# Ranking the second group of tokens earlier, and the last shared product after the block loop, in a routed feed-forward kernel

## The chip, the cores and the metric

The kernel runs on one core of a Trainium2 chip. A core has five engines that run their own instruction queues side by side and meet at semaphores: TensorE (PE, matrix products), VectorE (DVE), ScalarE (ACT), GpSimd (POOL) and SyncE (SP, which only issues transfers here). The metric is the device time of one execution in microseconds (us); lower is better.

## What is computed

The reference takes `x` (32 sequences of 64 tokens, 128 values each, 2048 tokens in all) and a context of the same shape. First it adds a causal cross attention of the normalised `x` to `x`. Then it adds a feed-forward layer with a shared expert, which every token passes, and eight routed experts, of which every token passes the two with the highest gate logits:

```python
x = x + attention(layernorm(x), ctx, ctx, w_q, w_k, w_v, causal)
n = layernorm(x).reshape(2048, 128)
shared = silu(n @ shared_w1.T) @ shared_w2.T               # 128 -> 512 -> 128
gates = softmax over the top 2 of (n @ gate_w.T), 0 for the six others
selected = sum over e of gates[:, e] * (silu(n @ w1[e].T) @ w2[e].T)
x = x + shared + selected
```

## The kernel before

The 2048 tokens are 16 tiles of 128. Four tiles make a quad (q = 0 to 3, 512 tokens), two quads make a group (g = 0, 1). Attention, the second normalisation and the choice of experts go by group; the shared expert goes by quad; the routed experts go by block.

**Routing.** DVE chooses the two experts of each token (`choose`, L924) and writes a 0/1 tile `chosen`. PE counts with it: `rank(g)` (L591) multiplies `chosen` by a triangle and by ones, which gives each token its place within its expert's rows, and `count()` (L606) gives the number of rows of each expert. DVE turns ranks into places (`assign`, L951), writes the gates (`put_gates`, L943, after a tanh on ACT, `gate_turn`, L799) and releases POOL with the semaphore `placed`. POOL then scatters the normalised rows of the group, tile by tile, into `routed` in device memory (`send`, L439): each token twice, once for its lower expert and once for its higher one. The order is: 8 low tiles of group 0, 3 high tiles of group 0, 8 low tiles of group 1, 13 high tiles. From the counts, DVE plans 39 blocks of 128 rows (`plan_blocks`, L976, semaphores `tails_known` and `blocks_known`). SP writes an empty row block behind each expert's rows and loads the blocks back (`load_block`, L339); the first blocks need fewer of the sends to have landed than the later ones (`rows_ready` 1, 2 or 3).

**The shared expert.** ACT normalises the rows of a quad (`normalise`, L762), PE transposes them (`transpose_x2n`, L579), ACT copies them out (`evacuate_x2nT`). `up(q, c0, c1)` (L614) makes the pieces c0 to c1 of the hidden layer, one product of 128 x 512 each, into two PSUM banks by turns; `hidden(q, c0, c1)` (L773) on ACT applies silu to each piece and writes it to `h_sb`, which holds two quads. `down(q)` (L628) makes 16 products of 128 x 128 from it, into one of two banks of `wide_ps`, and `add_shared(q)` (L1005) on DVE adds the result to x2 in `acc`. In the trace each of these products shows as two matmuls and two weight loads, so a `down` is 32 matmuls.

**The blocks.** For each of the 39 blocks PE transposes its rows (`turn_rows`, L685), makes the hidden layer with the expert's w1 (`block_up`, its products at L695), and the result with w2 (`block_down`, L699); ACT applies silu in between, DVE copies rows and weights and scales the result by the gate, and POOL scatters it to `picked`. After the loop SP loads `picked` back, first what the lower experts gave, then the higher; DVE adds both to `acc` (`add_results`, L964) and SP stores the quads.

**The order around the change** is written out by hand for every engine, and each engine works strictly in that order. On PE, after the attention of group 1:

```python
up(1, 0, 2); down(0); up(1, 2, HC); down(1)
transpose_x2n(1, 0); transpose_x2n(1, 1)
up(2, 0, 2); rank(1); count(); up(2, 2, HC)
up(3, 0, 2); down(2); up(3, 2, HC); down(3)
```

On ACT, `hidden(1, 0, HC)` stands before `normalise(1, 0)` and `normalise(1, 1)`, and `gate_turn(1)` between the pieces of `hidden(2)`. On DVE, `assign(1)`, `put_gates(1)`, `plan_blocks()`, `copy_rows(1)` come first, then the four `add_shared`, then the blocks.

Of the kernel before, what the change touches and what calls it, by code (L numbers as in the profile page):

```python
# [23 lines left out]
P = 128  # L24
# [26 lines left out]
def build(nc, acts, w_small, w1_cols, w2_cols, out_rows, routed, picked):  # L51
    QUADS, _, _, QW = acts.shape
    QT = QW // P
# [17 lines left out]
    with ExitStack() as ctx:  # L71
# [134 lines left out]
        ps_x2nT = ps_pT  # L206
        ps_s, ps_small, ps_route = (banks[1], banks[2]), banks[2], banks[3]
        ps_v = (wide_ps[:, 0, :], wide_ps[:, 1, :], wide_ps[:, 2, :], banks[1][:], banks[2][:], banks[1][:])
        ps_up, ps_y = (banks[1], banks[2]), (wide_ps[:, 0, :], wide_ps[:, 1, :])
        ps_xg, ps_hT = banks[0], (banks[1], banks[2], banks[4])  # L210
        ps_yb = tuple(wide_ps[:, k, :] for k in range(3))
        RANKS = TILES * NE
# [265 lines left out]
        def _(pe):  # L478
# [127 lines left out]
            def count():  # L606

                pe.wait_ge(o_read, GROUPS)

                for t in range(TILES):  # L610
                    last = mm(ps_count[:, 0:NE], ones_b[:], chosen[:, t, :], start=(t == 0), stop=(t == TILES - 1))
                last.then_inc(count_psum, 1)

            def up(q, c0, c1):  # L614

                if q == 0 and c0 == 0:
                    pe.wait_ge(ld_shared, 32)
                    pe.wait_ge(v_sbuf, 3 * GROUPS)
                if c0 == 0:
                    pe.wait_ge(x2nT_done, q + 1)  # L620
                for c in range(c0, c1):
                    n = q * HC + c
                    if n >= 2:
                        pe.wait_ge(h_sbuf, n - 1)
                    mm(ps_up[n % 2][:], w1_sb[:, NE, c * P:(c + 1) * P], x2nT[:, q * QW:(q + 1) * QW],  # L625
                       start=True, stop=True).then_inc(h_psum, 1)

            def down(q):  # L628

                pe.wait_ge(h_sbuf, HC * (q + 1))  # L630
                if q >= 2:
                    pe.wait_ge(acc_done, q - 1)
                elif q == 0:
                    pe.wait_ge(x2_done, 3 * GROUPS)
                    pe.wait_ge(o_read, GROUPS)
                for i in range(QT):
                    for c in range(HC):
                        last = mm(ps_y[q % 2][:, i * D:(i + 1) * D], h_sb[:, q % 2, c, i * P:(i + 1) * P],  # L638
                                  w2_sb[:, NE, c, :], start=(c == 0), stop=(c == HC - 1))
                last.then_inc(y_psum, 1)  # L640

# [26 lines left out]
            up(0, 2, HC)  # L668
            up(1, 0, 2)
            down(0)  # L670
            up(1, 2, HC)
            down(1)
            transpose_x2n(1, 0)
            transpose_x2n(1, 1)
            up(2, 0, 2)
            rank(1)
            count()
            up(2, 2, HC)
            up(3, 0, 2)
            down(2)  # L680
            up(3, 2, HC)
            down(3)


            def turn_rows(b, turn, u):  # L685
# [13 lines left out]
            def block_down(b, turn, u):  # L699
                e = pe.value_load(block_expert[0:1, bass.ds(b, 1)], min_val=0, max_val=NE)  # L700
                pe.wait_ge(hT_done, b + 1)
                if isinstance(b, int) and b == 0:
                    pe.wait_ge(acc_done, QUADS)
                if not (isinstance(turn, int) and turn == 0):
                    pe.wait_ge(yb_ready, b - U + 1)
                for c in range(HC):
                    last = mm(ps_yb[u][:, 0:D], hT[:, u, c * P:(c + 1) * P],  # L707
                              w2_sb[:, bass.ds(e, 1), c, :].rearrange("p a d -> p (a d)"),
                              start=(c == 0), stop=(c == HC - 1))
                last.then_inc(yb_psum, 1)  # L710

            pe.wait_ge(blocks_known, 1)
            pe.wait_ge(ld_experts, 32)
            turn_rows(0, 0, 0)
            turn_rows(1, 0, 1)
            block_up(0, 0)
# [7 lines left out]
                block_down(b, turn, u)  # L724

            all_turns(pe, block)

        @block.scalar
        def _(act):
# [38 lines left out]
            def evacuate_x2nT(g, q):  # L768
                n = QG * g + q
                act.wait_ge(x2nT_psum, n + 1)  # L770
                A(x2nT[:, n * QW:(n + 1) * QW], ps_x2nT[q][:], ACT.Copy).then_inc(x2nT_done, 1)  # L771
# [38 lines left out]
            hidden(0, 0, 2)  # L810
            evacuate_x2nT(0, 1)
            hidden(0, 2, HC)
            hidden(1, 0, HC)
            normalise(1, 0)
            normalise(1, 1)
            evacuate_x2nT(1, 0)
            evacuate_x2nT(1, 1)
            hidden(2, 0, 2)
            gate_turn(1)
            hidden(2, 2, HC)  # L820
            hidden(3, 0, HC)

            def block_hidden(b, turn, u):
# [6 lines left out]
        def _(dve):  # L830
# [174 lines left out]
            def add_shared(q):  # L1005
                dve.wait_ge(y_psum, q + 1)
                tiles = slice(q * QT, (q + 1) * QT)
                V.tensor_tensor(acc[:, tiles, :], ps_y[q % 2][:].rearrange("p (i d) -> p i d", i=QT), x2[:, tiles, :],  # L1008
                                ALU.add).then_inc(acc_done, 1)

            V.memset(probs[:], 0.0).then_inc(probs_clear, 1)
# [26 lines left out]
            put_gates(1)  # L1038
            plan_blocks()
            copy_rows(1)  # L1040
            for q in range(QUADS):
                add_shared(q)
            dve.wait_ge(blocks_known, 1)
            dve.wait_ge(ld_experts, 32)
# [34 lines left out]

            all_turns(dve, block, peeled=PEELED + 1)  # L1080
            result(BLOCKS - 1, TURNS - 1, U - 1)
            for q in range(QUADS):
                last = add_results(0, q)
            link(last)
            for q in range(QUADS):
                add_results(1, q).then_inc(high_added, 1)

# [37 lines left out]
```

## Time and profile before

| | |
|---|---|
| median of 3 runs | 190.24 us (184.79 to 190.52) |
| the profiled execution | 185.19 us |
| its span, first to last instruction | 183.3 us |
| its mean granted TensorE clock, as a share of full speed | 0.900 |
| PE busy | 139.1 us, 76% of the span |
| DVE, POOL, ACT busy | 86.7, 80.7 and 54.5 us |

The profile is one execution. A busy engine is one that executes; waits, branches and the issuing of transfers are not counted. The page also follows the chain of work that ended last back from the last instruction, and gives its shares by engine and by line. In the timelines a row is: start in us from the span's start, duration, engine, line, operation, what it writes and reads, how many instructions were merged into the row, and in brackets how long the engine had been idle before it and what ended that. "Issue" there is time in which the engine waited for nothing that the profile shows. Ends of matmuls are modelled; their starts are recorded.

### The profile page before, as it was taken

How to read it: one execution, taken by the hardware profiler on the slowest of the kernel's cores; microseconds unless marked ns; L12 is line 12 of the kernel's file. 1: busy time of each engine (PE TensorE's matmuls, PEld its weight loads, DVE VectorE, ACT ScalarE, POOL GpSimd, SP SyncE). 2: the span in 40 equal slices, each digit the busy share in tenths (PEclk: the TensorE clock that was granted, in tenths of full speed). 3: DMA queues.
4: the chain of work that ended last, by engine and by line, in shares of the span. 5: the costliest groups of instructions: out<-in, count | busy, mean ns of one | idle time of the engine just before them, and what ended most of it. 6: DMA issues, size and time to landing. Idle time of an engine off the chain costs nothing.

```text
span 183.3 us, 4140 instructions
## 1 busy us (share of the span) xinstructions
PE 139.1 (76%) x1085; PEld 123.8 (68%) x1086; DVE 86.7 (47%) x397; ACT 54.5 (30%) x101; POOL 80.7 (44%) x107
## 2 busy tenths in 40 slices
PE   6999976984899194000769999999999999999000
PEld 6678963471864191000759999999999999999000
DVE  5567989981007900000144645555455554643633
ACT  2239487520835100000203232322323233232000
POOL 6344054774004777782001454554555545455400
PEclk9999998899699969655599999999999999999955
DMA  5999950111001232120001112222222122213676
GB/s 183 332 377 334 424 232 15 62 47 44 0 5 31 89 103 76 58 75 30 15 0 48 43 46 75 68 60 75 58 61 72 48 85 58 85 45 110 195 214 244
DMA packets 16877, 19.35 MB, mean 106 GB/s; under 512 B 2515, under 2 KB 13782, under 8 KB 16608
## 3 DMA queue, kind: packets, MB, share of 16 engines
q1 hardware_dynamic: 14592, 14.93, 25.4%
q0 software_dynamic: 2272, 4.27, 7.1%
q8 instruction: 5, 0.08, 0.2%
q14 instruction: 8, 0.07, 0.1%
HBM read 12.86 MB, written 6.78 MB: 107 GB/s over the span
## 4 chain that ended last, share of the span: by engine, by line
PE 63%; another core or an unknown queue 19%; DMA 4%; ACT 4%; DVE 4%; issue 2%; POOL 2%; SPq 1%; DVEq 0%; POOLq 0%; ACTq 0%
PE bank L695 19%; PE wide_ps L707 19%; PE bank L625 6%; PE wide_ps L638 6%; PE bank L499 2%; DMA acts_sb<-picked 2%; PE bank L689 2%; ACT h_sb L778 2%; PE bank L485 2%; DMA picked<-y_sb,goes_to 2%; DVE x L884 1%; PE bank L549 1%; PE bank L587 1%; PE wide_ps L513 1%
## 5 line engine op out<-in xcount | busy, mean ns | idle before, releaser
L446 POOL DMA_INDIRECT routed<-sent,place x32 | 31.4, 982 | 25.9 <-DVE sent L948 16.8
L695 PE MATMUL bank<-xgT,w_blk 128*128 128x128 f32 x312 | 41.3, 275 | 0.1
L707 PE MATMUL wide_ps<-w_sb,hT 128*128 x312 | 41.2, 275 | 0.0
L825 ACT ACTIVATE hT<-bank 128x512 f32<-128x512 f32 x39 | 23.3, 597 | 57.2 <-PE bank L695 57.2
L638 PE MATMUL wide_ps<-w_sb,h_sb 128*128 128x128 f32 x128 | 20.4, 334 | 24.8 <-ACT h_sb L778 20.5
L638 PEld LDWEIGHTS wide_ps<-w_sb,h_sb 128*128 128x128 f32 x128 | 19.7, 247 | 28.1 <-ACT h_sb L778 22.2
L695 PEld LDWEIGHTS bank<-xgT,w_blk 128*128 128x128 f32 x312 | 37.9, 192 | 0.3 <-DVE goes_to L1055 0.3
L707 PEld LDWEIGHTS wide_ps<-w_sb,hT 128*128 128x128 f32 x312 | 38.0, 192 | 0.1
L474 POOL DMA_INDIRECT picked<-y_sb,goes_to x24 | 23.6, 983 | 21.2 <-DVE y_sb L1065 20.9
L468 POOL DMA_INDIRECT picked<-y_early,goes_to x15 | 14.8, 983 | 27.2 <-DVE y_early L1061 24.6
L778 ACT ACTIVATE h_sb<-bank 128x512 f32<-128x512 f32 x16 | 9.3, 596 | 39.5 <-remote 34.0
L1065 DVE TENSOR_SCALAR y_sb<-wide_ps,row_gate 128x128 f32<-128x128 f32 x24 | 8.4, 351 | 21.8 <-PE wide_ps L707 21.0
L625 PE MATMUL bank<-x2nT,w_sb 128*128 128x512 f32 x32 | 16.6, 649 | 1.0 <-ACT x2nT L771 1.0
L1008 DVE TENSOR_TENSOR acc<-wide_ps,x 128x512 f32<-128x512 f32 x4 | 2.7, 681 | 29.1 <-remote 22.9
L1052 DVE COPY w_blk<-w_sb 128x512 f32 x39 | 16.3, 417 | 0.0
L689 PE MATMUL bank<-ident,xg 128*128 128x128 f32 x39 | 10.7, 273 | 1.4 <-DVE xgT L1051 1.4
L1061 DVE TENSOR_SCALAR y_early<-wide_ps,row_gate 128x128 f32<-128x128 f32 x15 | 5.3, 351 | 13.6 <-PE wide_ps L707 11.8
L1051 DVE COPY xgT<-bank 128x128 f32<-128x128 f32 x39 | 11.0, 281 | 0.9 <-PE bank L689 0.5
L625 PEld LDWEIGHTS bank<-x2nT,w_sb 128*128 128x128 f32 x32 | 5.8, 203 | 7.1 <-issue 6.1
L968 DVE TENSOR_TENSOR acc<-acc,acts_sb 128x512 f32<-128x512 f32 x8 | 5.5, 692 | 4.7 <-DMA acts_sb<-picked 4.4
L689 PEld LDWEIGHTS bank<-ident,xg 128*128 128x128 f32 x39 | 5.6, 143 | 1.6 <-issue 1.6
L765 ACT ACTIVATE sent<-x,shift,rstd 128x128 f32<-128x128 f32 x16 | 6.5, 484 | 0.2 <-POOL shift L437 0.2
(146 smaller groups left out, 137.6 us busy)
## 6 DMA issues: line engine op xcount, KB each, us to landing
w_sb<-w_cols SPq DMA_DIRECT2D x2, 2048.0 KB, 14.1
xg<-routed SPq DMA_DIRECT2D x39, 66.0 KB
acts_sb<-acts SPq DMA_DIRECT2D x4, 512.0 KB, 6.5
acts_sb<-picked SPq DMA_DIRECT2D x8, 256.0 KB, 3.7
acts_sb<-acts SPq DMA_DIRECT2D x4, 256.0 KB, 7.2
out_rows<-acc SPq DMA_DIRECT2D x4, 256.0 KB, 2.2
routed<-empty_row SPq DMA_DIRECT2D x15, 66.0 KB
w_sb<-w_cols SPq DMA_DIRECT2D x2, 256.0 KB, 8.1
```

The source lines that it names most:

```text
L446: G.indirect_dma_start(routed, bass.IndirectOffsetOnAxis(place[:, i, k:k + 1].bitcast(U32), 0), sent[:, i, k, :], None).then_inc(sent_high ...
L468: G.indirect_dma_start(picked, bass.IndirectOffsetOnAxis(goes_to[:, b:b + 1], 0), y_early[:, b, :], None, bounds_check=2 * T - 1, oob_is_e ...
L474: G.indirect_dma_start(picked, bass.IndirectOffsetOnAxis(goes_to[:, b:b + 1], 0), y_sb[:, u, :], None, bounds_check=2 * T - 1, oob_is_err= ...
L625: mm(ps_up[n % 2][:], w1_sb[:, NE, c * P:(c + 1) * P], x2nT[:, q * QW:(q + 1) * QW], start=True, stop=True).then_inc(h_psum, 1)
L638: last = mm(ps_y[q % 2][:, i * D:(i + 1) * D], h_sb[:, q % 2, c, i * P:(i + 1) * P], w2_sb[:, NE, c, :], start=(c == 0), stop=(c == HC - 1))
L689: nc.tensor.transpose(ps_xg[:, 0:P], xg[:, u, 0:D], ident[:]).then_inc(xg_psum, 1)
L695: last = mm(ps_hT[u][:, c * P:(c + 1) * P], w1_blk[:, u, c * P:(c + 1) * P], xgT[:, u, :], start=True, stop=True)
L707: last = mm(ps_yb[u][:, 0:D], hT[:, u, c * P:(c + 1) * P], w2_sb[:, bass.ds(e, 1), c, :].rearrange("p a d -> p (a d)"), start=(c == 0), st ...
L778: A(h_sb[:, q % 2, c, :], ps_up[(q * HC + c) % 2][:], ACT.Silu).then_inc(h_sbuf, 1)
L825: A(hT[:, u, :], ps_hT[u][:], ACT.Silu).then_inc(hT_done, 1)
L1051: V.tensor_copy(xgT[:, u, :], ps_xg[:, 0:P]).then_inc(xgT_done, 1)
L1052: V.tensor_copy(w1_blk[:, u, :], w1_sb[:, bass.ds(e, 1), :].rearrange("p a h -> p (a h)"))
```

## The change

`rank(1)` and `count()` move on PE from behind `up(2, 0, 2)` to behind `down(0)`, and `down(1)` moves behind the two transposes of group 1. `up(2)` is issued in one piece. On ACT `normalise(1, *)` moves ahead of `hidden(1)`, and `gate_turn(1)` between the pieces of `hidden(1)`. `down(3)` moves behind the block loop, `add_shared(3)` into DVE's final additions; for this the products of the four quads get four places in PSUM by name (wide_ps 0, wide_ps 1, wide_ps 0 again, and bank 3, which held the routing's logits and ranks), so that only `down(2)` still waits for an `add_shared`. PE waits for all 16 hidden pieces before the first block, since nothing else does so now.

```diff
-        ps_up, ps_y = (banks[1], banks[2]), (wide_ps[:, 0, :], wide_ps[:, 1, :])
+        ps_up, ps_y = (banks[1], banks[2]), (wide_ps[:, 0, :], wide_ps[:, 1, :], wide_ps[:, 0, :], banks[3][:])
...
-                if q >= 2:
-                    pe.wait_ge(acc_done, q - 1)
+                if q == 2:
+                    pe.wait_ge(acc_done, 1)
...
-                        last = mm(ps_y[q % 2][:, i * D:(i + 1) * D], h_sb[:, q % 2, c, i * P:(i + 1) * P],
+                        last = mm(ps_y[q][:, i * D:(i + 1) * D], h_sb[:, q % 2, c, i * P:(i + 1) * P],
...
             up(0, 2, HC)
             up(1, 0, 2)
             down(0)
+            rank(1)
+            count()
             up(1, 2, HC)
-            down(1)
             transpose_x2n(1, 0)
             transpose_x2n(1, 1)
-            up(2, 0, 2)
-            rank(1)
-            count()
-            up(2, 2, HC)
+            down(1)
+            up(2, 0, HC)
             up(3, 0, 2)
             down(2)
             up(3, 2, HC)
-            down(3)
...
-                    pe.wait_ge(acc_done, QUADS)
+                    pe.wait_ge(acc_done, QUADS - 1)
...
             pe.wait_ge(ld_experts, 32)
+            pe.wait_ge(h_sbuf, HC * QUADS)
             turn_rows(0, 0, 0)
...
             all_turns(pe, block)
+            down(QUADS - 1)
...
-            hidden(1, 0, HC)
             normalise(1, 0)
             normalise(1, 1)
+            hidden(1, 0, 2)
+            gate_turn(1)
+            hidden(1, 2, HC)
             evacuate_x2nT(1, 0)
             evacuate_x2nT(1, 1)
-            hidden(2, 0, 2)
-            gate_turn(1)
-            hidden(2, 2, HC)
+            hidden(2, 0, HC)
             hidden(3, 0, HC)
...
-            for q in range(QUADS):
+            for q in range(QUADS - 1):
                 add_shared(q)
...
-            for q in range(QUADS):
-                last = add_results(0, q)
-            link(last)
+            for q in range(QUADS - 1):
+                add_results(0, q)
+            add_shared(QUADS - 1)
+            dve.wait_ge(acc_done, QUADS)
+            link(add_results(0, QUADS - 1))
```

## Rows read from the trace of the kernel before

**Rows 1.** The page, chain that ended last: shares of the span by engine

```profile
PE 63%; another core or an unknown queue 19%; DMA 4%; ACT 4%; DVE 4%; issue 2%; POOL 2%; SPq 1%; DVEq 0%; POOLq 0%; ACTq 0%
```

**Rows 2.** Waits, whole span: engine, what waited, for whom: us together, times, longest

```profile
ACT h_sb L778 <- remote: 34.0, 2, 26.6
DVE acc L1008 <- remote: 22.9, 1, 22.9
```

**Rows 3.** Timeline, 36 to 52 us

```profile
36.78 0.17 DVE L896 SCALAR_TENSOR_TENSOR shift<-mv,rstd 128x8 f32<-128x8 f32 x1
...
37.91 3.81 PE L638 MATMUL wide_ps<-w_sb,h_sb 128*128 128x128 f32 x32 [0.48 <-issue]
...
40.88 0.23 DVE L931 TENSOR_TENSOR chosen<-first,second 128x64 bf16<-128x64 f32 x1
...
41.56 1.88 PE L625 MATMUL bank<-x2nT,w_sb 128*128 128x512 f32 x4
...
42.50 0.96 POOL L446 DMA_INDIRECT routed<-sent,place  x1 [0.30 <-issue]
...
45.46 1.08 ACT L778 ACTIVATE h_sb<-bank 128x512 f32<-128x512 f32 x2 [7.39 <-remote]
46.43 3.18 ACT L765 ACTIVATE sent<-x,shift,rstd 128x128 f32<-128x128 f32 x8
...
46.60 5.46 PE L638 MATMUL wide_ps<-w_sb,h_sb 128*128 128x128 f32 x32 [3.16 <-ACT h_sb L778]
```

**Rows 4.** Timeline, 63 to 97 us

```profile
63.53 5.44 PE L638 MATMUL wide_ps<-w_sb,h_sb 128*128 128x128 f32 x32 [3.84 <-issue]
...
68.81 1.88 PE L625 MATMUL bank<-x2nT,w_sb 128*128 128x512 f32 x4
...
77.71 18.34 SPq L349 DMA_DIRECT2D xg<-routed  x4
...
82.94 0.96 POOL L446 DMA_INDIRECT routed<-sent,place  x1 [0.30 <-issue]
85.27 0.09 POOL L463 MEMSET mark_only<- 1x1 f32 x1 [1.37 <-DMA routed<-sent,place]
...
86.90 1.08 ACT L778 ACTIVATE h_sb<-bank 128x512 f32<-128x512 f32 x2 [26.58 <-remote]
88.04 5.67 PE L638 MATMUL wide_ps<-w_sb,h_sb 128*128 128x128 f32 x32 [17.35 <-ACT h_sb L778]
...
93.55 0.27 PE L689 MATMUL bank<-ident,xg 128*128 128x128 f32 x1
...
94.76 0.29 DVE L1051 COPY xgT<-bank 128x128 f32<-128x128 f32 x1 [0.31 <-issue]
...
95.56 1.16 PE L695 MATMUL bank<-xgT,w_blk 128*128 128x128 f32 x8
```

**Rows 5.** Timeline, 55 to 58 us

```profile
55.04 0.56 PE L601 MATMUL bank<-chosen,ones_b 128*128 128x64 bf16 x15
...
55.63 0.22 DVE L955 TENSOR_TENSOR rest<-bank,region_start 128x64 f32<-128x64 f32 x1 [12.87 <-PE bank L601]
...
55.85 3.84 PE L625 MATMUL bank<-x2nT,w_sb 128*128 128x512 f32 x8
...
57.20 0.96 POOL L446 DMA_INDIRECT routed<-sent,place  x1 [13.74 <-DVE sent L948]
```

**Rows 6.** Windows: busy us and instructions by engine (PE, PEld, DVE, ACT, POOL), clock, DMA share, GB/s

```profile
80.00:90.00 10.00, 1.96 (x9) 1.96 (x10) 0.69 (x1) 1.08 (x2) 3.07 (x5) 0.50 0.14 41
```

**Rows 7.** Timeline, 167 to 180 us

```profile
167.63 2.09 PE L707 MATMUL wide_ps<-w_sb,hT 128*128 x16
...
173.62 0.69 DVE L968 TENSOR_TENSOR acc<-acc,acts_sb 128x512 f32<-128x512 f32 x1 [0.35 <-DMA acts_sb<-picked]
...
177.10 1.50 DVE L968 TENSOR_TENSOR acc<-acc,acts_sb 128x512 f32<-128x512 f32 x2 [2.79 <-DMA acts_sb<-picked]
```

More of the change, by code:

```diff
@@ L1007, in add_shared @@
                 tiles = slice(q * QT, (q + 1) * QT)
-                V.tensor_tensor(acc[:, tiles, :], ps_y[q % 2][:].rearrange("p (i d) -> p i d", i=QT), x2[:, tiles, :],
+                V.tensor_tensor(acc[:, tiles, :], ps_y[q].rearrange("p (i d) -> p i d", i=QT), x2[:, tiles, :],
                                 ALU.add).then_inc(acc_done, 1)
```

## The prediction

> **What bounds the kernel now.** I read the page's chain of waits first. TensorE (PE) holds most of it, and nearly all of that is the block loop, which the change leaves as it is. The next share, 19%, is put down to "another core or an unknown queue" [rows 1], in a program of one core. The list of waits names its places: ScalarE (ACT) before `hidden` (L778), twice, 34.0 us together, and VectorE (DVE) before `add_shared` (L1008), 22.9 us [rows 2]. The timelines then say what they waited for. `down(0)` starts at 37.91 and runs 3.81 us, `up(1,2..3)` starts at 41.56 and runs 1.88 us, so PE is through at about 43.4; yet ACT, which needs only that result, starts at 45.46 [rows 3]. Later `down(2)` (63.53, 5.44 us) and `up(3,2..3)` (68.81, 1.88 us) end by 70.7, and ACT goes on at 86.90 [rows 4]. I call these two stretches the holds: matmuls that the trace shows as ended, whose readers are not let go. The reader should see what is common to both. Each starts with 32 back-to-back products of a `down` while GpSimd (POOL) issues its scatters one after the other, and each ends soon after POOL's last one: 42.50 + 0.96 = 43.46, then 45.46; 82.94 + 0.96 = 83.90, its landing seen at 85.27, then 86.90 [rows 3, 4]. `down(1)` at 46.60 [rows 3] ran while POOL was idle, and ACT has no third wait of that kind [rows 2]. After the second hold come two activations, all of `down(3)` (88.04, 5.67 us), and only then the first block: its transpose at 93.55, its first products at 95.56 [rows 4]. From 80 to 90 us PE is busy 1.96 us of 10, at a granted clock of 0.50, which is 1.2 GHz [rows 6].
>
> So the start of the block loop is set by POOL's second run of 21 scatters: 57.20 to 83.90, 26.7 us, plus 3.0 us to the release, plus 95.56 - 86.90 = 8.66 us of work after it [rows 4, 5]. That run starts late because rank(1) runs at 55.04, although its input `chosen` was ready at 40.88 + 0.23 = 41.11; POOL idles 13.74 us for it [rows 3, 5].
>
> **The change, part by part.** All sums are against the profiled execution: 185.19 us, of which 183.3 us are span and 1.9 us lie around it. It is close to the lowest of the three runs (184.79); their median is 190.24, 2.7% above it, and nothing in the trace tells me what the two slower ones did.
>
> *Rank and count after `down(0)`.* The same 16 + 16 small matmuls (0.56 us for the ranks' [rows 5]) move from 55.04 to about 41.7, the end of `down(0)`; `chosen` is there. POOL's first run of 11 scatters is still under way until 43.46, so their results should fall into the first hold. Earliest they come out with `down(0)`'s, at 45.4. Latest, if what is held comes out at the pace of the instructions ahead: 72 instructions (32 + 4 matmul records and as many weight loads) took 45.46 - 37.91 = 7.55 us, so 62 more take 6.5 us, 51.9. I take the middle, 48.6, since the trace speaks for neither. From the rank's result to POOL's first send it is 57.20 - 55.6 = 1.6 us (assign, gates, issue [rows 5]). The second run therefore starts at 50.2 instead of 57.20: 7.0 us earlier, bounds 10.2 and 3.7.
>
> *Normalisation forward.* `normalise(1,*)`, eight activations, 3.18 us [rows 3], now stands before `hidden(1,0)`. Its input is known at 36.78 + 0.17 = 36.95, so it ends near 40.2 and its rows are ready before any send needs them. It delays `hidden(1,0..1)` by about 3 us, covered by `down(0)` until 41.7; without that cover it would cost those 3 us. The tanh of the gates waits for `dm`, ready before the first hold ends, so it costs nothing. `up(2,*)` in one piece changes no count of instructions.
>
> *Sends and SP.* The 21 sends are the same at 26.7 us in all; SP's eight tail rows and its look-ups start earlier by the same amount, behind `tails_known`. SP had issued the first block's load at 77.71, 9 us before the release [rows 4], so SP is not what is late.
>
> *`down(2)`* writes wide_ps 0 as before, `down(3)` a bank of its own (the routing bank, read out by then), so `down(3)` needs no wait for `acc_done`. PE now waits for the 16 hidden activations ahead of the first transpose, which before was implied by `down(3)`. Behind that wait stands the whole loop.
>
> *`down(3)` behind the loop.* It leaves the path: its 5.67 us [rows 4], and DVE's `add_shared(3)` in front of the first block's copy. At the end it starts after the last block's products (167.63 + 2.09 = 169.7), lasts 3.8 to 5.7 us, so its result is there by 175.4 at worst. DVE's last low addition was at 173.62 and the first high one at 177.10, waiting for its load [rows 7]. The moved addition (0.69 us, the one that DVE does between 80 and 90 us [rows 6]) and the last low one after it (0.69 us) end by 176.8, inside that cover. Were the cover gone, it would cost up to 5.7 + 0.7 us.
>
> *The sum.* If the second hold again covers `down(2)` and `up(3,2..3)`, it ends 7.0 us earlier, at 79.9. Then two activations (1.1 us [rows 4]), the transpose and DVE's copies: 0.3 us, and 95.56 - 94.76 = 0.80 us from copy to products [rows 4]. That is 2.2 us, against 8.66. PE starts cold: `down(3)` paid 5.67 - 3.81 = 1.9 us for that [rows 3, 4] and now the first blocks pay it. So 7.0 + 8.66 - 2.2 - 1.9 = 11.6 us, and 185.19 - 11.6 = 173.6 us. With the bounds of the shift: 170.4 to 176.9.
>
> **Rivals.** *The hold already catches `down(1)` and lasts until the run's end.* Now `down(1)` runs at about 47 to 54, beside the start of the second run, which before it did not. Then after the release at 79.9 there is left: one activation 0.6, four `up` pieces 3.84, `down(2)` 5.44, two `up` 1.88, one activation 0.6, start 1.1 = 13.5 us [rows 4, 5], first products at 93.4 instead of 95.56: 183.0 us. For it: two of two `down`s under a run were held. Against: only two of ACT's waits are held in all [rows 2], though `up` pieces ran beside both runs, and both held `down`s began well into their run, 37.91 and 63.53 [rows 3, 4], not at its start.
>
> *PE's results come out at the pace of PE's own instruction count.* Then rank and count themselves lengthen the first hold: 96 instructions at 7.55/72 = 0.105 us put the rank's result at 48.0, and 132 put `up(1,2)` at 51.8; `down(1)` starts near 52.9, and 68 instructions at the second hold's pace, (86.90 - 63.53)/72 = 0.325 us, end at 75.0; 13.5 us more give 88.5, a gain of 7.1 us: 178.1 us. For it: the two holds had equal counts. Against: they lasted 7.5 and 23.4 us. The Trainium skill, page "NOTIFIC — the notification-queue block", section 7.1, speaks for such a mechanism and against this change: records of instructions are pushed back rather than lost inside the block, and this can stall an engine. No run here shows such a stall by its counter.
>
> *No hold in the second run.* Then `down(2)` ends in the sixties, and the loop waits for SP's first load, 7.0 us earlier than 77.71, 70.7 [rows 4]; products from about 72.5, 162 us. Against: both runs so far had one.
>
> *Other side: the rank's result stays in until about 55.* Place: the first hold, fed by 62 more instructions. POOL's second run then starts where it did, `down(1)` is caught as in the first rival, and 13.5 us instead of 8.66 stand behind a release at 86.90: 190.0 us. It loses from a shift under 4.8 us on, and over 2% from under 1.1 us. Against: POOL has nothing to send while it waits, and the first hold ended 2.0 us after its last send.
>
> *The change doesn't do what it says* is in the first rival at its bound of 3.7 us: 186.3 us, no gain.
>
> **How the numbers follow.** Chances: hold on `down(2)` as before 0.40; hold from `down(1)` 0.20; pace of instructions 0.17; no hold 0.08; other side 0.15. The time is that of the first, 173.6 us, its own range 170.4 to 176.9. The range for 8 in 10 leaves out most of the no-hold case and of the other side: 166 to 187 us. A measurement of this kernel tells about 2% from no change. Faster by that: 0.40 + 0.17 + 0.08 = 0.65; within it, the hold from `down(1)`, 0.20; slower 0.15.
>
> **What would show it.** POOL's second run starting near 50 with 21 sends 1.29 us apart ((82.94 - 57.20)/20); ACT's longest wait before L778 ending 2 to 3 us after the last send; the first transpose two activations behind it, no L638 in between; 32 L638 matmuls after the last block and `add_shared` before the last low addition, with the high additions still waiting for their loads. A hold that begins while `down(1)` is the last L638 is the first rival; a second run starting at 47 or 52 moves the time inside its range. I am wrong altogether if the holds have a cause other than POOL's runs, so that they don't move with them.

## The result: 2.3% faster, with the hold where the first rival had it

The changed kernel takes 185.54 us (median of 10 executions, 180.55 to 188.08), the kernel before on the same chip 187.64 us (10 executions, 184.78 to 193.52). Some executions of these two, and of the kernels below, are a few per cent slower than the rest, whatever the kernel; ratios leave them out, and this one is 0.977, 95% interval 0.973 to 0.981: faster, though whether by 2% the interval leaves open. The profiled execution took 180.62 us (185.19 before), its span is 178.7 us (183.3), its mean clock 0.909 (0.900). I had forecast 173.6 from 185.19, or 6.3% less. The measured 180.6 is inside my range of 166 to 187, but only because the range reached out to a rival.

The changed kernel's page, its chain, and then its list of waits (engine, what waited, for whom: us together, times, longest):

```profile
PE 56%; another core or an unknown queue 15%; DVE 13%; DMA 8%; issue 4%; SPq 1%; ACT 1%; POOLq 0%; DVEq 0%; POOL 0%
```

```profile
ACT h_sb L778 <- remote: 26.2, 1, 26.2
...
DVE acc L1008 <- remote: 23.5, 1, 23.5
```

Of the two holds of [rows 2] one is left in this list, as long as before. Where it lies now, the timeline of the changed kernel says (start, duration, engine, line, operation; in brackets the idle time before and what ended it):

```profile
42.60 0.20 PE L598 MATMUL bank<-chosen,before 128*128 128x64 bf16 x1 [0.66 <-DVE chosen L931]
42.64 0.42 PE L601 MATMUL bank<-chosen,ones_b 128*128 128x64 bf16 x9
...
43.98 0.18 PE L601 MATMUL bank<-chosen,ones_b 128*128 128x48 bf16 x1 [0.92 <-issue]
...
44.00 0.17 DVE L938 TENSOR_SCALAR low_side<-best_is_low 128x8 f32<-128x8 f32 x1 [1.75 <-remote]
...
44.70 0.19 PE L601 MATMUL bank<-chosen,ones_b 128*128 128x40 bf16 x1 [0.53 <-issue]
45.41 0.25 PE L601 MATMUL bank<-chosen,ones_b 128*128 128x32 bf16 x4 [0.52 <-issue]
...
47.37 0.96 POOL L446 DMA_INDIRECT routed<-sent,place  x1 [3.69 <-DVE sent L948]
...
50.06 3.95 PE L638 MATMUL wide_ps<-w_sb,h_sb 128*128 128x128 f32 x32
...
53.84 1.88 PE L625 MATMUL bank<-x2nT,w_sb 128*128 128x512 f32 x4
```

```profile
73.13 0.96 POOL L446 DMA_INDIRECT routed<-sent,place  x1 [0.30 <-issue]
...
77.09 0.69 DVE L1008 TENSOR_TENSOR acc<-wide_ps,x 128x512 f32<-128x512 f32 x1 [23.53 <-remote]
77.13 1.09 ACT L778 ACTIVATE h_sb<-bank 128x512 f32<-128x512 f32 x2 [26.23 <-remote]
77.78 5.49 PE L625 MATMUL bank<-x2nT,w_sb 128*128 128x512 f32 x8 [22.06 <-ACT h_sb L778]
...
83.10 3.73 PE L638 MATMUL wide_ps<-w_sb,h_sb 128*128 128x128 f32 x32
...
86.67 1.88 PE L625 MATMUL bank<-x2nT,w_sb 128*128 128x512 f32 x4
...
90.59 1.16 PE L693 MATMUL bank<-xgT,w_blk 128*128 128x128 f32 x8
```

The second run starts at 47.37 instead of 57.20 [rows 5], 9.8 us earlier. `down(1)` (50.06) now runs beside it and is the `down` that is caught: it and `up(2,0..1)` are through by 55.7, and ACT goes on at 77.13, 3.0 us after the last send's end at 74.09, as before. So the release also comes 9.8 us earlier (86.90 before [rows 4]). But behind it now stand four pieces of `up`, `down(2)` and two pieces more, 13.46 us to the first products instead of 8.66. PE starts that work at half clock (windows: busy us and instructions of PE, PEld, DVE, ACT, POOL; granted clock; DMA share; GB/s):

```profile
77.00:80.00 3.00, 2.22 (x3) 1.17 (x4) 0.69 (x1) 1.20 (x3) 0.00 (x0) 0.50 0.10 23
80.00:90.00 10.00, 8.86 (x43) 5.25 (x41) 0.90 (x3) 3.48 (x6) 0.00 (x0) 0.94 0.00 0
```

What is left is 95.56 - 90.59 = 5.0 us, of which the span shows 4.6.

The first hold has shrunk, but it is still there and touches more than PE's readers. At 44.00 a step of DVE (L938), which waits only for DVE's own step before it (ended 42.25), starts 1.75 us late; for group 0, with no sends under way, the same step followed within 0.03 us.

At the end of the kernel the timeline shows the moved `down(3)` and its addition (L1008, by now from a bank of its own) inside the cover that the loads of the higher experts' results give:

```profile
162.67 2.09 PE L705 MATMUL wide_ps<-w_sb,hT 128*128 x16
...
164.60 3.74 PE L638 MATMUL bank<-w_sb,h_sb 128*128 128x128 f32 x32
...
168.79 0.68 DVE L1008 TENSOR_TENSOR acc<-bank,x 128x512 f32<-128x512 f32 x1
...
169.51 0.69 DVE L968 TENSOR_TENSOR acc<-acc,acts_sb 128x512 f32<-128x512 f32 x1
172.33 1.48 DVE L968 TENSOR_TENSOR acc<-acc,acts_sb 128x512 f32<-128x512 f32 x2 [2.13 <-DMA acts_sb<-picked]
```

DVE still waits 2.13 us for its load after it (2.79 before [rows 7]). That end costs nothing.

### The profile page after: what moved, and what is told of

The parts are those of the page before. It is cut to its first block, busy times and chain, and to the rows that moved or that the text cites. A ratio compares the mean times of both kernels' runs of the same rounds, so it can differ in the third digit from the quotient of the medians.

```text
span 178.7 us, 4141 instructions
## 1 busy us (share of the span) xinstructions
PE 137.2 (77%) x1085; PEld 120.4 (67%) x1086; DVE 86.6 (48%) x397; ACT 54.6 (31%) x101; POOL 80.8 (45%) x107
## 3 DMA queue, kind: packets, MB, share of 16 engines
q1 hardware_dynamic: 14592, 14.93, 26.2%
## 4 chain that ended last, share of the span: by engine, by line
PE 56%; another core or an unknown queue 15%; DVE 13%; DMA 8%; issue 4%; SPq 1%; ACT 1%; POOLq 0%; DVEq 0%; POOL 0%
PE bank L693 20%; PE wide_ps L705 19%; PE bank L625 5%; DMA acts_sb<-acts 3%; DVE x L884 3%; PE bank L687 2%; DMA acts_sb<-picked 2%; PE wide_ps L638 2%; DVE stat L853 2%; DMA picked<-y_sb,goes_to 2%; PE bank L499 2%; PE bank L549 1%; PE wide_ps L513 1%; PE bank L587 1%
## 5 line engine op out<-in xcount | busy, mean ns | idle before, releaser
L625 PE MATMUL bank<-x2nT,w_sb 128*128 128x512 f32 x32 | 19.3, 742 | 22.8 <-ACT h_sb L778 22.1
L625 PEld LDWEIGHTS bank<-x2nT,w_sb 128*128 128x128 f32 x32 | 6.5, 226 | 30.7 <-ACT h_sb L778 24.3
L778 ACT ACTIVATE h_sb<-bank 128x512 f32<-128x512 f32 x16 | 9.3, 595 | 38.2 <-remote 26.2
L1008 DVE TENSOR_TENSOR acc<-wide_ps,x 128x512 f32<-128x512 f32 x3 | 2.1, 685 | 32.6 <-remote 23.5
L638 PEld LDWEIGHTS wide_ps<-w_sb,h_sb 128*128 128x128 f32 x96 | 11.3, 196 | 1.7 <-issue 1.7
L638 PE MATMUL wide_ps<-w_sb,h_sb 128*128 128x128 f32 x96 | 11.5, 278 | 0.5 <-issue 0.5
```

The costliest lines, as they stand in the source:

```text
L638: last = mm(ps_y[q][:, i * D:(i + 1) * D], h_sb[:, q % 2, c, i * P:(i + 1) * P], w2_sb[:, NE, c, :], start=(c == 0), stop=(c == HC - 1))
L778: A(h_sb[:, q % 2, c, :], ps_up[(q * HC + c) % 2][:], ACT.Silu).then_inc(h_sbuf, 1)
```

## The experiments

The ratios below compare with the kernel before on the same chip; spans are those of the profiled execution (a dash where it isn't compared).

| kernel | median us | ratio to before (95%) | span |
|---|---|---|---|
| late_down3_only | 181.95 | 0.979 (0.972 to 0.986) | 180.2 |
| rank_only | 186.66 | 1.001 (0.990 to 1.012) | 185.1 |
| row_576 | 180.27 | 0.970 (0.961 to 0.978) | 178.9 |
| small_down1, wide_down1 | 175.56, 174.32 | one execution each | 173.7, 172.5 |
| spaced_sends, pause_in_sends, spaced_512 | 180.74, 174.67, 172.90 | one execution each | 179.0, 172.8, 171.0 |
| late_down1 | 173.11 | 0.938 (0.915 to 0.961) | 170.6 |
| late_pause | 171.17 | 0.916 (0.911 to 0.921) | 167.3 |
| late_spaced_512 | 173.80 | 0.928 (0.921 to 0.935) | - |
| late_spaced_256 | 169.48 | 0.902 (0.896 to 0.909) | - |
| late_spaced_64 | 166.71 | 0.898 (0.890 to 0.907) | 164.8 |
| late_spaced_picks | 175.63 | 0.932 (0.921 to 0.943) | - |
| before_spaced_256 | 179.61 | 0.969 (0.960 to 0.977) | 178.3 |

### Each half of the change alone

late_down3_only is the kernel before with `down(3)` behind the loop; rank_only is the changed kernel with `down(3)` back in front of it.

```diff
# late_down3_only, against the kernel before
             up(3, 2, HC)
-            down(3)
...
             all_turns(pe, block)
+            down(QUADS - 1)
# rank_only, against the changed kernel
             up(3, 2, HC)
+            down(QUADS - 1)
...
             all_turns(pe, block)
-            down(QUADS - 1)
```

> The kernel before with one part of the change: down(3) and its addition behind the block loop, ranks and normalisation where they were. Every theory of the hold (matmuls that ended, their readers not let go until POOL's scatter run is over) leaves the hold where it was, on down(2), released near 86.9 us. Then two activations, the transpose and the copies: first block products near 89.3, against 95.56 before and 90.59 after the whole change. If that is so this part alone gives 4 to 6 us, at least what the whole change gave (4.6 us of profiled execution). If the moved down(3) were exposed at the end it would give under 2 us.

> The whole change but down(3), which stays ahead of the block loop. If the earlier scatter run is worth what the first rival of the prediction says, the run starts near 47.4, the hold catches down(1) and is released near 77.1, and 13.5 us plus down(3) (3.8 us) and its addition (0.7 us) follow: first products near 95, against 95.56 before, so no gain that can be told from none (184 to 186 us). If the earlier run by itself is worth the 9.8 us by which it moves, first products come near 86 and the time near 176.

The first alone gives 0.979, within its interval as much as the whole change (0.977), if a little less than the 4 to 6 us expected (0.021 of the time is 3.9 us); the second alone gives nothing (1.001). late_down3_only's timeline, and rank_only's:

```profile
87.16 1.09 ACT L779 ACTIVATE h_sb<-bank 128x512 f32<-128x512 f32 x2 [26.64 <-remote]
88.50 0.45 PE L688 MATMUL bank<-ident,xg 128*128 128x128 f32 x1 [17.62 <-ACT h_sb L779]
...
89.78 2.07 PE L694 MATMUL bank<-xgT,w_blk 128*128 128x128 f32 x8
```

```profile
77.01 1.09 ACT L778 ACTIVATE h_sb<-bank 128x512 f32<-128x512 f32 x2 [25.17 <-remote]
...
89.50 3.84 PE L638 MATMUL bank<-w_sb,h_sb 128*128 128x128 f32 x32 [0.69 <-ACT h_sb L778]
...
95.17 1.16 PE L694 MATMUL bank<-xgT,w_blk 128*128 128x128 f32 x8
```

With `down(3)` moved alone the release stays at 87.16 and the first products follow 2.6 us later. They run at half clock (2.07 us for what takes 1.16 us in rank_only): of the 6.0 us gained after the release, 3.6 are left at the last block's products. With the ranks moved alone the release comes at 77.01, 9.9 us earlier, and 18.2 us of work stand behind it instead of 8.7: first products at 95.17 against 95.56. What the early run gains is paid back behind the release.

### Is it the length of the rows sent?

> The changed kernel with routed rows of 576 bytes instead of 528 (ROW = 144), a whole number of 64-byte units; nothing else changes. If the hold comes from writes of rows that are no whole number of such units, ACT is not held after down(1): its longest wait before L778 falls from 26.2 us to under 8, the block loop starts by 75 and the time falls below 168 us. If it comes from POOL issuing scatters back to back, or from the dense matmuls beside them, whatever the row's length, the release stays at 77 within 1.5 us and the time at 180 to 182.

```diff
-ROW = 132
+ROW = 144
```

No: the span is 178.9, ACT's hold 27.6 us against 26.2, the release at 77.15 against 77.13.

### Is it the count of PE's instructions beside the sends?

small_down1 leaves out three quarters of `down(1)`; wide_down1 makes it from 8 matmuls of 512 columns, about the same time on PE with a quarter of the instructions. Both change the result of the second quad: small_down1 leaves it incomplete, and in wide_down1 the two operands change roles, so its product comes out transposed.

```diff
# small_down1
-                    for c in range(HC):
+                    n = 1 if q == 1 else HC
+                    for c in range(n):
# wide_down1
+                if q == 1:
+                    for c in range(HC):
+                        last = mm(ps_y[q], w2_sb[:, NE, c, :], h_sb[:, 1, c, :], start=(c == 0), stop=(c == HC - 1))
-                for i in range(QT):
+                for i in range(QT if q != 1 else 0):
```

> The changed kernel with down(1) cut to 4 of its 16 products (one chunk of the hidden layer instead of four, so the shared result of the second quad is left incomplete): 8 matmuls in place of 32. If a hold needs a dense stretch of some 32 matmuls beside POOL's run, down(1) no longer starts one: up(2) and up(3,0..1) go through, the hold falls on down(2) as the prediction had it, and after the release at 77 only two activations stand before the first block: first products near 79.5, time 169 to 171. If the hold begins after so much of POOL's run whatever PE does, the release is the same and what is left after it lies between 2.5 and 13.5 us. If any matmul beside the run is held, first products stay near 90.

> The changed kernel with down(1) made as 4 products of 512 columns (the shared result of the second quad comes out transposed) instead of 16 of 128: PE is busy about as long (3.4 us for 3.8) with 8 matmuls and 8 weight loads in place of 32 and 32. If the number of instructions in a stretch starts the hold, this down(1) does not start one and the release leaves 2 to 4 us, as with down(1) cut to a quarter: first products 10 us earlier than after the change, near 80. If it is the time that PE is busy, or any down beside POOL's run, first products stay near 90.5.

wide_down1's timeline:

```profile
51.17 3.62 PE L638 MATMUL wide_ps<-h_sb,w_sb 128*128 128x512 f32 x8
...
55.27 0.69 DVE L1011 TENSOR_TENSOR acc<-wide_ps,x 128x512 f32<-128x512 f32 x1 [1.75 <-PE wide_ps L638]
...
64.00 3.64 PE L641 MATMUL wide_ps<-w_sb,h_sb 128*128 128x128 f32 x30
...
77.46 0.69 DVE L1011 TENSOR_TENSOR acc<-wide_ps,x 128x512 f32<-128x512 f32 x1 [21.49 <-remote]
...
81.22 2.07 PE L696 MATMUL bank<-xgT,w_blk 128*128 128x128 f32 x8
```

PE is as long in `down(1)` (3.62 us against 3.95), beside the same sends, but DVE has its result at once (55.27). The next dense `down`, `down(2)` with its 32 small matmuls, is caught instead (DVE at 77.46), and the first products come at 81.22, 9.4 us earlier. small_down1, with 8 small matmuls, lets `down(1)` pass in the same way: `down(2)` is caught, and its first products come at 83.08, later than the 79.5 expected, with a run of sends that itself began 3.1 us later. With PE as busy, a quarter of the instructions was not held, so the number of instructions in so short a time seems to have a part in it, not the busy time alone; the roles of the operands changed with it, and no run parts the two. The pieces of `up` pass, but slowly: ACT's activations in wide_down1 follow one another by 1.4 to 2.8 us between 56.0 and 62.4. PE is delayed too: behind the caught `down(2)` its own instructions start at 68.79, 70.89, 73.68, 75.09 and 77.18, some multiple of 0.70 us apart.

### Is it the pace of POOL's sends?

All fills below are `link(G.memset(idle[:, 0:n], 0.0))` on POOL, into a tile that nobody reads. spaced_sends and spaced_512 put one of 1024 or 512 columns after each of the 21 sends of the second run, pause_in_sends puts six of 1024 once, after the tenth of them:

```diff
# spaced_sends (n = 1024), spaced_512 (n = 512)
             for i in range(GT, TILES):
                 send(i, 0)
+                link(G.memset(idle[:, 0:n], 0.0))
             for i in range(HIGH_AHEAD, TILES):
                 send(i, 1)
+                link(G.memset(idle[:, 0:n], 0.0))
# pause_in_sends
+                if i == 4:
+                    for _ in range(6):
+                        link(G.memset(idle[:], 0.0))
```

> The changed kernel with a fill of an unused tile (128 x 1024) on POOL after every one of the 21 scatters of the second run, so that a scatter comes every 2.2 to 2.6 us instead of 1.27. If the hold needs POOL's scatters close upon each other, it is gone: ACT goes on within 3 us of down(1)'s neighbours, all hidden pieces are done by 66, the 13.5 us that stood behind the release are no longer there, and the block loop starts on the blocks whose rows are there. If any running series of scatters holds PE, ACT stays held until that longer run ends (near 100) and the time rises above 200. If PE's own number of instructions sets the hold's length, its end stays at 77 within 3 us.

> The changed kernel itself, with the fill of 128x512 after each of the 21 sends: sends 1.75 us apart, down(1) within the run. Pace as the cause, with a bound below 1.75: no hold of down(1) or down(2), first products near 70 as with sends 2.2 us apart, rows for the later blocks at about 87 instead of 97, so span 179.0 - 9 = 170, a few us either way. Bound between 1.75 and 2.2: down(1) is held to the run's end, release near 88, first products at 101, span 189.

> The changed kernel with one pause of about 6 us on POOL (six fills of an unused tile) after the tenth of the 21 scatters of the second run, near 60 us. If the hold lasts as long as POOL scatters without a break, ACT is let go in the pause, 2 to 4 us after its start (62 to 65), the up pieces that follow are not held, and only down(2) can be held again, to the run's end near 83.5: first block products near 86. If the hold ends when PE's backlog has gone through at a fixed pace, the release stays near 77 or moves by less than the pause; if only the run's end releases it, near 83.5, with first products near 97.

spaced_512's timeline; then pause_in_sends':

```profile
47.89 3.82 PE L641 MATMUL wide_ps<-w_sb,h_sb 128*128 128x128 f32 x32
...
52.61 0.60 ACT L781 ACTIVATE h_sb<-bank 128x512 f32<-128x512 f32 x1 [3.81 <-issue]
...
56.95 3.73 PE L641 MATMUL wide_ps<-w_sb,h_sb 128*128 128x128 f32 x32
...
61.58 0.60 ACT L781 ACTIVATE h_sb<-bank 128x512 f32<-128x512 f32 x1 [3.83 <-PE bank L628]
...
64.58 1.16 PE L696 MATMUL bank<-xgT,w_blk 128*128 128x128 f32 x8 [0.21 <-DVE goes_to L1058]
...
89.25 0.47 PE L690 MATMUL bank<-ident,xg 128*128 128x128 f32 x1 [9.81 <-DMA xg<-routed]
...
99.46 1.09 ACT L828 ACTIVATE hT<-bank 128x512 f32<-128x512 f32 x2 [7.40 <-remote]
```

```profile
59.04 0.96 POOL L447 DMA_INDIRECT routed<-sent,place  x1 [0.30 <-issue]
59.99 6.01 POOL L460 MEMSET idle<- 128x1024 f32 x6
61.75 0.69 DVE L1012 TENSOR_TENSOR acc<-wide_ps,x 128x512 f32<-128x512 f32 x1 [8.30 <-remote]
61.79 1.09 ACT L782 ACTIVATE h_sb<-bank 128x512 f32<-128x512 f32 x2 [9.86 <-remote]
```

This shows, in one execution each, that the pace makes the hold. With sends 1.8 us apart instead of 1.26, `down(1)` and `down(2)` run beside them at full density and ACT waits only for PE itself (3.8 us, a `down`'s length): no hold. The first products come at 64.58, 26 us earlier, and PE's clock is at its upper level for them (granted 1.00 from 64 to 66 us). And a hold ends 1.8 us after the sends pause (59.99 to 61.79), in the middle of the run, just as it ends 3.0 us after the last of them. pause_in_sends then goes on with back-to-back sends and catches `down(2)` anew (ACT waits 9.4 us more), so its first products come at 82.82 (expected near 86). The fills themselves are not what prevents a hold: in the block loop of the kernel before, POOL's scatters go out at 99.90, 101.73, 103.61 and 105.51, some 1.9 us apart with no fill between them, and ACT's wait of 1.3 us there is for PE.

Of the 26 us in spaced_512, 7.7 are left in the span. The slower run lands its last rows at 87.05, and PE waits 9.81 us for the blocks that need them; then POOL works off the results of the early blocks, 1.29 us apart, and ACT waits 7.40 us, until 99.46, for matmuls of which the first had ended at 94.8: a hold of the same kind. With 2.2 us between the sends (spaced_sends) there was no hold either, but the last rows came at 94.86 and the span is 179.0.

### With the held `down` out of the way

late_down1 puts `down(1)` behind the loop as well, with a third place in `h_sb`, and gives the four quads their final order 0, 2, 1, 3:

```diff
-            down(1)
             up(2, 0, HC)
...
             all_turns(pe, block)
-            down(QUADS - 1)
+            down(1)
+            down(3)
```

late_pause is late_down1 with four fills of 1024 after the eleventh send of the second run. late_spaced_512, _256 and _64 are late_down1 with a fill of so many columns after each of the 21 sends. late_spaced_picks is late_spaced_256 with the same fill also after each scatter of the early blocks' results.

> The changed kernel with down(1) too behind the block loop, with a third place in h_sb for the hidden layer of the last quad, and the final additions and stores in the order of quads 0, 2, 1, 3. Only down(2) then stands beside POOL's second run. If a down that is held is what keeps the up pieces behind it, the release at 77 leaves two activations, first products come near 79.7 instead of 90.6 and the end moves by 10.9 less what the second late down costs behind the loop (3.7 us of PE and 0.7 of DVE against 2.1 us of cover, so 0 to 2.5): 169.5 to 172.5 us, about 0.92 of the kernel before. If the up pieces are held by POOL's run whatever stands before them, first products stay near 90 and the time rises to 181 to 184.

> The kernel with down(1) behind the loop too, with one pause in POOL's second run instead of a slower pace: four fills of 128x1024 (some 3.9 us) after the eleventh send, when PE has just ended down(2) and up(3,2..3). If a pause lets the hold go as it ends sends: the two activations go some 2 us after the eleventh send, at 63 to 64 instead of 77.1, and the first products follow near 66.5. The ten sends left run from 65.5 to 78, back to back, beside the first blocks. If the blocks are not held then: span 156 to 158. If the blocks' own products build a new hold beside those ten sends, they stand until about 81: span 163 to 170. If a pause does nothing: the release moves to 81 and the span is 174.6.

late_down1's timeline, then late_pause's:

```profile
55.90 3.73 PE L637 MATMUL wide_ps<-w_sb,h_sb 128*128 128x128 f32 x32
...
77.16 1.08 ACT L777 ACTIVATE h_sb<-bank 128x512 f32<-128x512 f32 x2 [19.41 <-remote]
...
80.51 2.08 PE L691 MATMUL bank<-xgT,w_blk 128*128 128x128 f32 x8
```

```profile
63.07 0.69 DVE L1010 TENSOR_TENSOR acc<-wide_ps,x 128x512 f32<-128x512 f32 x1 [9.83 <-remote]
63.11 1.09 ACT L780 ACTIVATE h_sb<-bank 128x512 f32<-128x512 f32 x2 [5.38 <-remote]
...
67.48 2.07 PE L694 MATMUL bank<-xgT,w_blk 128*128 128x128 f32 x8
...
76.88 0.60 ACT L827 ACTIVATE hT<-bank 128x512 f32<-128x512 f32 x1 [6.69 <-remote]
```

late_down1 is what I had forecast for the change: the hold catches `down(2)`, the release stays at 77.16, only the start of the blocks stands behind it, and the time is 173.1 us, near the 173.6 of my first case. late_pause shows the hold let go at 63.11, 1.9 us into its pause (61.20), and made anew by the blocks' own products beside the ten sends left (6.69 us until 76.88), as one of its three cases had it.

> The kernel with down(1) behind the loop too, with a fill of 128x512 on POOL after each of the 21 sends of the second run, which puts them some 1.75 us apart (0.96 + 0.28 + 0.5) instead of 1.26. It makes the run end near 47.1 + 21 x 1.75 + 2 = 86 instead of 75.1. If the pace of the sends is what starts the hold and 1.75 us is slow enough (in the block loop, 1.9 us apart, none was seen; 2.2 us apart none either): no wait of ACT before L778 over 5 us, first products near 66 instead of 80.5, some ten blocks done while the run ends, then rows for the rest at about 87: span 157 to 167. If any dense stretch of products beside sends is held, whatever their pace: release near 88, span 170.6 + 11 = 181 to 182.

> The same with a fill of 128x256: sends some 1.5 us apart, the run ends near 47.1 + 21 x 1.5 + 2 = 80.6. If the bound of the pace lies below 1.5 us: no hold, first products near 65, span 157 to 163, better than the fill of 512 by up to 5 us. If it lies above: the hold stands and moves with the run's end, release near 82.7 instead of 77.1, span 176.

> The kernel with down(1) behind the loop too, with a fill of only 128x64 on POOL after each of the 21 sends of the second run: sends some 1.4 us apart, between the 1.26 at which down(2) was held and the 1.57 at which nothing was. If 1.4 us is slow enough: no wait of ACT before L778's counterpart over 4 us, first products near 65, the run's end at 47 + 21 x 1.4 + 2 = 78.4, some 4 us before the one with 1.57, and the span 2 to 4 us below its fast runs (165.4 to 167.9 by their times), so 162 to 166. If not: down(2) is held to the run's end, release near 80.5, first products at 83.9, span 174.

> The kernel with sends 1.57 us apart, and the same fill of 128x256 also after each of the fifteen scatters of the early blocks' results. Without it these scatters ran 1.29 us apart just after the sends, and ACT's hidden of the next blocks went out 7.4 us after their matmuls. If that is the same hold, made by the scatters' pace: these waits fall under 3 us and the time falls by 3 to 6 us, to 163.5 to 166.5. If the delay there is of another kind (the clock coming back from half speed, loads that are late): no change, 169.5, or up to 2 us more by the fills.

> The kernel before, in its old order, with a fill of 128x256 on POOL after each of the 21 sends of the second run: sends 1.57 us apart from 57.2 on, the run ends near 57.2 + 21 x 1.57 + 2 = 92. The first hold (down(0), first run) stays as it is. If the pace makes the second hold: no wait of ACT of 26.6 us, down(2) and down(3) end by about 72, the first products come when the first rows do, near 77, instead of 95.56, and the rest of the rows at 93: span 183.3 - 10 = 170 to 177. Then most of what the changed order can bring is had without it. If not: release at 95, span 192.

late_spaced_64's timeline, then a row of before_spaced_256, whose `down(2)` ends at 65.55 + 5.44 = 70.99:

```profile
54.50 3.73 PE L640 MATMUL wide_ps<-w_sb,h_sb 128*128 128x128 f32 x32
...
58.07 1.88 PE L629 MATMUL bank<-x2nT,w_sb 128*128 128x512 f32 x4
...
60.50 0.69 DVE L1010 TENSOR_TENSOR acc<-wide_ps,x 128x512 f32<-128x512 f32 x1 [6.96 <-remote]
61.23 1.31 ACT L780 ACTIVATE h_sb<-bank 128x512 f32<-128x512 f32 x2 [5.94 <-PE bank L629]
```

```profile
71.02 0.69 DVE L1011 TENSOR_TENSOR acc<-wide_ps,x 128x512 f32<-128x512 f32 x1 [5.02 <-issue]
```

The pace and the hold go together by degrees. DVE's result of `down(2)` comes 60.50 - 58.23 = 2.3 us after the matmuls' end with sends 1.41 us apart (late_spaced_64), 77.12 - 59.63 = 17.5 us with 1.26 (late_down1), and at 1.57 (before_spaced_256) and 1.8 us (spaced_512) the readers of a `down` wait for PE alone. My yes-or-no expectation for late_spaced_64 missed that: there is a short hold, and beside the first blocks another wait of up to 4.5 us (ACT, until 78.29). The kernel is still the best of all; its last rows land at 79.14. At 166.7 us it beats the changed kernel by 0.977 - 0.898 = 8% of the time before.

late_spaced_256 and _512 gave times of 169.5 and 173.8, some 1.9 us more than their spans, where I had spans up to 163 and 167: I had priced neither the wait for the last rows (9.8 us in spaced_512) nor the hold that the early blocks' result scatters make. late_spaced_picks takes that hold away (ACT's wait of 7.4 us at that place is 3.0 us), as expected of the same cause, but it came out slower, where I had expected 3 to 6 us less. In its trace, of an execution of 178.3 us (its quickest took 172.2), POOL needs 2.1 us for each result where PE makes one in 1.9, falls behind, and DVE waits 8.0 us for free buffers at 123.7. Whether that is what the quickest lost isn't shown.

before_spaced_256 has no second hold either (its longest wait of ACT before L781 is 10.1 us, for `down(2)`, which itself waits for DVE), first products at 79.08 instead of 95.56, but a span of 178.3 us, worse than the 170 to 177 expected: its last rows land at 94.20, the picks' hold follows (7.8 us), and most of the gain is given back.

## Why the prediction was right or wrong

**What held.** That the two waits are holds, that they go with POOL's runs, and that they move with them: the release moved by 9.77 us, the run by 9.83. That `down(3)` comes off the path and hides at the end: late_down3_only gains by it, and the tail's cover stood. That the first rival, if true, leaves 13.5 us behind the release: 13.46, but that close by luck, since two of its terms were off against each other. The four `up` pieces were taken at 3.84 us and needed 5.3 (77.78 to 83.10), with the clock at 0.50 until 80; `down(2)` was taken at 5.44 and needed 3.57 (83.10 to 86.67). The hold's length after the last send, 3.0 us, was right as well.

**The step that failed** is the one that chose the main case: "If the second hold again covers `down(2)`". I gave it 0.40 and the hold from `down(1)` 0.20. Against the rival I had put that both held `down`s began well into their run, not at its start. That was two cases, and in neither had a `down` stood at the start of a run to be tried. The runs show otherwise: the hold caught `down(1)` (50.06) and let go at 77.13, with 13.46 us of work behind it instead of 2.2. In the changed kernel, wide_down1, small_down1 and late_down1 alike, the first dense `down` that PE issues while POOL sends back to back is the one that is caught. By the prediction's own times `down(1)` (47 to 54) ran beside the start of the run, and two of two `down`s beside a run had been held, so the rows at hand spoke for the rival more than 0.20 says.

**The term that was mis-sized** is the shift, 7.0 us taken, 9.8 measured, near the early bound of 10.2. The ranks did feel the first hold (their last matmuls start 0.7 us apart, at 43.98, 44.70 and 45.41), but their results were not queued behind it as I had it for the late bound. The two errors pull in opposite directions: 2.8 us more gained, and 13.46 - 2.2 = 11.3 us more behind the release. The 1.9 us for a cold PE must not be added again: they are inside the 13.46, where the `up` pieces run at half clock, and the first blocks find a PE at pace (clock 0.94 from 80 to 90 us, against 0.50 before [rows 6]; 1.16 us for the first products). 173.6 - 2.8 + 11.3 - 1.9 = 180.2 us; the profiled execution took 180.6. The cold start itself is real, 2.4 us in late_down3_only, where I had 1.9.

**The other rivals.** The pace of PE's own instruction count may have the cause in part, since 8 wide matmuls passed where 32 small ones were held (wide_down1). But it gave 178.1 us by a rate of 0.325 us an instruction that this hold doesn't follow: 27.1 us (50.06 to 77.13) for the same 68, 0.40 each, and its end goes with the end of the sends or with a pause in them. The Trainium skill, page "NOTIFIC — the notification-queue block", section 7.1, says that records of instructions are pushed back inside the block rather than lost, and that this can stall an engine. These runs fit that in outline, since PE and ACT are slowed and then let go all at once; no run reads such a counter, and the page doesn't say that sends by POOL have a part in it.

**What stays open.** What the sends and PE's results share. A path that the sends, 1.26 us apart, nearly fill, and on which a burst of small matmuls then waits, fits most of the fifteen runs, and a hold that shortens as the pace slows (17.5, 2.3, none) is what it would do. That is argued, not shown. Against its simplest form, the second hold of pause_in_sends ended at 77.04 to 79.17, before its last send was through (79.92), and the one of late_pause at 76.88, before its last send at 76.94 had ended, while that of the changed kernel outlasted its run. The trace's semaphore events place the delay between a matmul's end and its signal, and not with the reader: `down(1)` of the changed kernel ends at 54.01, and the step of its semaphore is recorded at 77.07; in late_down1 `down(2)` ends at 59.63, its step at 77.09; in spaced_512 the two are at 51.71 and 51.72. One rival is untested: every trace comes with the profiler recording, so no run tells whether the recording has a part in the hold.

## What to carry to other kernels

A wait whose named releaser was done long ago is to be explained before anything is moved around it: here sends slowed by fills alone took 7.7 us off the changed kernel's span (spaced_512, one execution) where the whole reordering had taken 4.6, and with `down(1)` behind the loop a fill of 64 columns between the sends cut a hold of 17.5 us to 2.3. When a stretch of work is started earlier, list what it now runs beside, and what then stands behind its end; the part that gets ahead can be paid back in full by the part that falls behind. Of two halves of a change, try each alone: one of them may carry all of the gain.

## What was new of the hardware

GpSimd's back-to-back indirect scatters, 1.26 us apart, kept the readers of 32 finished TensorE products waiting up to 23.1 us after the products' end (54.01 to 77.09). At 1.41 us apart it was 2.3 us for a `down` and up to 4.5 beside the first blocks, at 1.57 none for a `down`; a pause in the scatters ended it within 1.9 us. The same product made in 8 matmuls of 512 columns instead of 32 of 128, with the operands' roles exchanged and about as long on TensorE, was not caught. The rows' length (ROW 132 or 144) didn't matter.
